# Moving entries, sums, silus and transposes in the scan of a decoder layer

## The chip, the cores and the metric

The kernel runs on one core of a Trainium2 chip, as one launch. The metric is the device time in microseconds (us), median of the runs. The core's engines are TensorE (PE, its weight loads PEld), VectorE (DVE), ScalarE (ACT), GpSimd (POOL) and the queue of SyncE (SP), which issues DMAs. Each works through its own instructions in order; they meet at semaphores.

## What is computed

One decoder layer over x of shape (32, 128, 128) in float32: a Mamba block, a cross-attention on a context and a mixture of experts, with a layernorm behind each. Only the first two matter here:

```python
xr = x @ W_in;  xs, res = split(xr)
u  = silu(causal_conv4(xs) + conv_b)                 # per channel
delta = softplus((u @ W_x)[..., :64] @ W_dt + b_dt)
h_t = exp(delta_t * A) * h_(t-1) + delta_t * B_t * u_t   # the scan, 256 x 16 states
y  = (sum_n h * C + u * D) * silu(res)
x  = layernorm(x + y @ W_out)
x  = layernorm(x + attention(x, ctx, ctx, mask))     # 16 heads of 8, rotary, causal
x  = layernorm(x + moe(x))                           # 8 experts, top 2
```

## The kernel before

The 32 sequences are taken in G = 8 blocks m = 0 to 7 of four sequences, 512 tokens each. In the loop over m (TensorE lines 1623 to 1716, ScalarE 764 to 841, VectorE 1117 to 1190, GpSimd 537 to 568) every block goes through a scan and then through an attention. Work of neighbouring blocks is woven in: parts(m) gives w = m - 1 (routing of the previous block), e = m + 1 (step size, B, C, keys and first scan steps of the next) and c = m + 2 (projection, convolution and gate of the one after). c exists in blocks 0 to 5 and e in blocks 0 to 6. Nothing plans the order at run time: each engine's order is written out by hand, by the loop index k = 1 to 15 within the scan and line by line behind it.

The scan has 16 steps (the code's units) k. For a step, TensorE forms its inputs in PSUM (entries, L1425, 32 small products), ScalarE the decays (decay, L662, four exponentials) and VectorE runs the scan (states, L956, about 2.2 us); GpSimd multiplies the states by C (times_c, L496). States lie in a ring of eight places, so step 8 may overwrite the place of step 0 only when the first sum has read it. TensorE adds four steps at a time into y_ps: y_add(m, 0) to y_add(m, 3) (L1447), here the first, second, third and last sum. In iteration k TensorE first issues the entries of step k + 1, ScalarE the decays of step k + 2, and VectorE the scan of step k; after that come the other pieces of that iteration.

Woven into the scan for block c: x_t and x_in (transposes of x and their copy), conv (L1354) into bank 6, its copy conv_out (L604), the taps on VectorE (taps_in, L922, three for each half h), and the gate's projection res (L1360) with its copy res_out (L608). All of these share PSUM bank 6, so conv of half 1 waits for the taps of half 0, and res for all taps. For block e: B's transposes (b_columns) and the transposes of delta times u (du_t, L1402, two banks r = 0 and 1, copied by duT_out, L655); GpSimd has step_sum, step_times_u and step_resets. In blocks from 2 on GpSimd also issues scatters (L528) between its products.

Behind the scan: the queries are projected (queries), rotated and added on VectorE (rope_q L1004, add_q L1009), the last product with C runs on VectorE (last_times_c L961), and ScalarE copies x1T (x1_in L691) and writes the keys by heads (own_k L682, needs the third sum). The scores of sequence t come in two halves (scores(g, t, 0), scores(g, t, 1), L1520 and L1527): the first needs the query and the own keys, the second for t = 0 the gated y (gated L977), which needs the last sum. VectorE takes the maxima (L1014) and ScalarE the exponentials (exps L703, two groups of eight). first_out, first_stats, ln_scale1 (L669, L671) and first_norm (L998) are the first layernorm; x1_t, queries and rope_q follow for the second pair of sequences; keys and rope_k (L1467, L972) for block e.

ScalarE's silu needs another function table than exp and ln; preload_act_table_set loads one (silus, L610 to L616).

Of the kernel before, what the change touches and what calls it, by code (L numbers as in the profile page):

```python
# [44 lines left out]
def build(nc, a, out):  # L45
    ctx = ExitStack()
    with ctx:
# [533 lines left out]
        def _(act):  # L581
# [11 lines left out]
            def u_silu(c, h):  # L593
                at(act, "taps_sb", 6 * c + 3 * h + 3)
                A(u[:, c % 2, h, :], u[:, c % 2, h, :], ACT.Silu, bias=conv_b[:, h:h + 1]).then_inc(s["u_sb"], 1)
# [11 lines left out]
                at(act, "res_ps", 2 * c + h + 1)  # L607
                A(sres[:, c % 3, h, :], bank[6], ACT.Copy).then_inc(s["res_sb"], 1)  # L608

            def silus(c):  # L610
                nc.scalar.preload_act_table_set("silu_and_others")
                for h in range(2):
                    u_silu(c, h)
                at(act, "res_sb", 2 * (c - 2) + 2)
                A(sres[:, c % 3], sres[:, c % 3], ACT.Silu).then_inc(s["sres_sb"], 1)
                nc.scalar.preload_act_table_set("natural_log_exp_and_others")  # L616
# [147 lines left out]
            for m in range(G):  # L764
                w, e, c = parts(m)
                g = m
                for k in range(1, NU):
                    if k + 2 < NU:
                        decay(m, k + 2, range(NQ))
                    if w is not None:  # L770
                        if k == 4:
                            x2_in(w)
                    if c is not None and k == 5:
                        x_in(c, 6)
                    if w is not None and k == 5:
                        logits_out(w)
                    if e is not None:
                        if k == 2:
                            dtl_out(e, 5)
                            c_out(e, 5)  # L780
                    if w is not None and k == 2:
                        ln_scale2(w)
                    if e is not None:
                        if k in (3, 4):
                            step_parts(e, k - 3, 4 + k - 3)
                        if k == 5:
                            step_exp(e, 0)
                            step_exp(e, 1)
                        if k == 6:
                            step_log(e)  # L790
                        if k == 7:
                            btok_out(e, 7)
                    if c is not None:
                        if k == 6:
                            conv_out(c, 0)
                        if k == 9:
                            conv_out(c, 1)
                        if k == 12:
                            res_out(c, 0)
                    if k == 9:  # L800
                        v_out(g)
                    if k == 12:
                        ln_scale1(g, 0)
                if c is not None:
                    res_out(c, 1)
                x1_in(g, 0)
                for j in range(4):
                    own_k(g, j)
                if e is not None:
                    duT_out(e, 0, 6)  # L810
                if c is not None:
                    silus(c)
                if e is not None:
                    duT_out(e, 1, 6)
                exps(g, 0, 0)
                ln_scale1(g, 1)
                exps(g, 0, 1)
                x1_in(g, 1)
                for t in range(S):
                    pT_out(g, t, 0)  # L820
                    if t == S - 1:
                        if e is not None:
                            decay(e, 0, range(2))
                        widen(g, t)
                        if e is not None:
                            decay(e, 0, range(2, NQ))
                    if t + 1 < S:
                        exps(g, t + 1, 0)
                    pT_out(g, t, 2)
                    if t + 1 < S:  # L830
                        exps(g, t + 1, 1)
                if e is not None:
                    decay(e, 1, range(2))
                rdenT_out(g, S - 1)
                if e is not None:
                    decay(e, 1, range(2, NQ))
                    decay(e, 2, range(NQ))
                else:
                    ln_scale2(g)
                    x2_in(g)  # L840
                    logits_out(g)
# [60 lines left out]
        def _(dve):  # L902
# [214 lines left out]
            for m in range(G):  # L1117
                w, e, c = parts(m)
                g = m
                if w is not None:  # L1120
                    normed(w, S - 1)
                for k in range(2, NU):
                    states(m, k)
                    if w is not None:
                        if k == 2:
                            second_stats(w)
                            second_spread(w)
                        if k == 3:
                            second_norm(w)
                    if c is not None and k == 7:  # L1130
                        taps_in(c, 0, 6, (2, 1, 0))
                    if c is not None and k == 9:
                        taps_in(c, 1, 6, (2, 1))
                    if k == 10:
                        gated(g, 0)
                        if c is not None:
                            taps_in(c, 1, 6, (0,))
                    if k == 12:
                        first_stats(g, 0)
                        first_spread(g, 0)  # L1140
                    if k == 13:
                        first_norm(g, 0)
# [191 lines left out]
        def _(pe):  # L1334
# [288 lines left out]
            for m in range(G):  # L1623
                w, e, c = parts(m)
                g = m
                for k in range(1, NU):
# [13 lines left out]
                        x_t(c, 6)  # L1640
                    if k in (4, 5):
                        y_begin(m, k - 4)
                    if k == 5:
                        y_add(m, 0)
                    if k == 8:
                        values(g)
                    if e is not None:
                        if k == 1:
                            low_steps(e, 5)
                        if k == 3:  # L1650
                            step(e, 0, 4)
                            step(e, 1, 5)
                        if k == 6:
                            b_columns(e, 7)
                        if k == 14:
                            du_t(e, 0, 6)
                    if c is not None:
                        if k == 5:
                            conv(c, 0, 6)
                        if k == 8:  # L1660
                            conv(c, 1, 6)
                        if k in (11, 13):
                            res(c, (k - 11) // 2, 6)
                    if k == 11:
                        residual(g, 0)
                        first_out(g, 0)
                    if k == 15:
                        queries(g, 0)
                scores(g, 0, 0)
                if e is not None:  # L1670
                    du_t(e, 1, 6)
                y_add(g, 3)
                residual(g, 1)
                scores(g, 0, 1)
                first_out(g, 1)
                if e is not None:
                    c_t(e, 0)
# [132 lines left out]
```

## Time and profile before

| | |
|---|---|
| runs | 1003.8, 1006.6 and 1008.0 us, median 1006.6 us |
| profiled execution | 1007.6 us, of which its span 1005.8 us |
| busy, share of the span | PE 86%, PEld 56%, DVE 74%, ACT 72%, POOL 57% |
| chain that ended last | PE 42%, ACT 21%, DVE 20%, issue 12%, POOL 3% |
| DMA | 66 MB, mean 66 GB/s |
| granted TensorE clock, mean | 0.957 of full speed |

The span runs from the first to the last instruction. The chain is followed back from the last instruction, at each step to what released it; "issue" is time in which an engine waited for nothing that the profile shows. The eight blocks take about 690 of the 1006 us, the experts and the end most of the rest. A timeline row gives the start in us from the span's start, the length, the engine, the line, the operation, output and inputs by name, a count, and in brackets how long the engine was idle before it and what ended that.

### The profile page before, as it was taken

The page shows a single profiled execution, that of the slowest core. Times are in us where ns is not written, and L with a number is a line of the kernel's source. Part 1 is how long each engine was busy: PE and PEld are TensorE (multiplying, and loading weights), DVE is VectorE, ACT ScalarE, POOL GpSimd, SP SyncE. Part 2 cuts the span into 40 slices and gives each one's busy share as a digit, 9 for nine tenths or more (in the row PEclk, how much of TensorE's full clock was granted, in tenths as well). Part 3 has the DMA queues.
Part 4 walks back from the last instruction along what each step waited for, and adds up shares of the span by engine and source line. Part 5 has one row for each costly group of instructions (what it writes and reads, how often), then busy time and mean ns, then how long its engine had stood idle before and what let it go on. Part 6 is the DMA issues. An engine that isn't in the chain of part 4 may idle for free.

```text
span 1005.8 us, 29419 instructions
## 1 busy us (share of the span) xinstructions
PE 862.5 (86%) x10139; PEld 568.1 (56%) x10140; DVE 742.3 (74%) x1503; ACT 724.7 (72%) x2229; POOL 576.4 (57%) x386
## 2 busy tenths in 40 slices
PE   5588998988899899899989888887918999999997
PEld 2234554554455445445545544543518999999972
DVE  2588788778878977887897896797645666666647
ACT  3687996898799599789969976965814555555556
POOL 2588358629837964973986598395251333333310
PEclk8799999999999999999999999999958999999999
DMA  3426102400610430070051015004041111111144
GB/s 105 113 59 145 35 4 62 109 18 8 164 27 15 105 83 15 12 167 17 14 127 54 15 42 115 8 10 173 10 148 41 47 48 47 48 47 48 47 127 151
DMA packets 68476, 66.10 MB, mean 66 GB/s; under 512 B 9041, under 2 KB 62481, under 8 KB 67985
## 3 DMA queue, kind: packets, MB, share of 16 engines
q1 hardware_dynamic: 63440, 55.58, 21.6%
q0 software_dynamic: 4352, 8.99, 2.6%
q8 instruction: 68, 1.11, 0.5%
q14 instruction: 40, 0.32, 0.1%
q10 hardware_dynamic: 576, 0.10, 0.1%
HBM read 48.51 MB, written 16.13 MB: 64 GB/s over the span
## 4 chain that ended last, share of the span: by engine, by line
PE 42%; ACT 21%; DVE 20%; issue 12%; POOL 3%; DMA 1%; DVEq 0%; SPq 0%; POOLq 0%; ACTq 0%
ACT prob L703 8%; PE pair_a L1727 7%; PE pair_b L1731 7%; DVE prob L956 6%; ACT decays L662 5%; DVE hst L956 5%; PE pair_b L1527 3%; PE bank L1739 3%; PE y_ps L1739 3%; PE bank L1538 3%; DVE u L922 2%; PE pair_a L1559 2%; PE pair_a L1467 2%; PE y_ps L1447 1%; PE y_ps L1527 1%
## 5 line engine op out<-in xcount | busy, mean ns | idle before, releaser
L662 ACT ACTIVATE decays<-w,a_neg 128x256 f32<-128x256 f32 x512 | 218.8, 509 | 47.0 <-DVE prob L956 30.0
L496 POOL TENSOR_TENSOR hst<-hst,c_rep 128x1024 f32<-128x1024 f32 x64 | 151.4, 2374 | 12.2 <-DVE hst L956 11.7
L576 POOL DMA_INDIRECT y<-aoT,dest x72 | 76.9, 1068 | 138.4 <-DVE aoT L1278 134.8
L496 POOL TENSOR_TENSOR prob<-prob,c_rep 128x1024 f32<-128x1024 f32 x56 | 132.2, 2370 | 9.4 <-DVE prob L956 8.9
L528 POOL DMA_INDIRECT xg<-x_all,pos x64 | 65.3, 1021 | 89.9 <-DVE pos L1106 78.7
L703 ACT ACTIVATE prob<-pair_b,nmax 128x128 f32<-128x128 f32 x256 | 90.1, 399 | 2.1 <-DVE nmax L1014 2.1
L703 ACT ACTIVATE prob<-y_ps,nmax 128x128 f32<-128x128 f32 x256 | 90.6, 412 | 0.0
L956 DVE TENSOR_TENSOR_SCAN prob<-decays,pair_b 128x1024 f32<-128x1024 f32 x32 | 72.8, 2275 | 24.0 <-issue 18.6
L1425 PE MATMUL pair_a<-w,du_tok 64*32 64x256 f32 x1792 | 64.2, 395 | 28.8 <-DVE prob L956 15.0
L1425 PE MATMUL pair_b<-w,du_tok 64*32 64x256 f32 x2048 | 71.8, 390 | 19.3 <-DVE prob L956 11.9
L488 POOL TENSOR_TENSOR w<-diag,b_tok 128x1024 f32<-128x1024 f32 x32 | 61.9, 1959 | 37.1 <-ACT b_tok L643 23.1
L1727 PE MATMUL pair_a<-qk,u 128*128 128x128 f32 x592 | 79.9, 279 | 0.0
L1731 PE MATMUL pair_b<-qk,u 128*128 128x128 f32 x592 | 79.2, 277 | 0.0
L849 ACT ACTIVATE zabs<-pair_a 128x512 f32<-128x512 f32 x74 | 44.2, 598 | 46.0 <-PE pair_a L1727 46.0
L1538 PE MATMUL bank<-ident,prob 128*128 128x128 f32 x512 | 70.7, 279 | 5.2 <-ACT pT L713 5.2
L1727 PEld LDWEIGHTS pair_a<-qk,u 128*128 128x128 f32 x592 | 73.6, 196 | 0.0
L1731 PEld LDWEIGHTS pair_b<-qk,u 128*128 128x128 f32 x592 | 73.1, 194 | 0.0
L956 DVE TENSOR_TENSOR_SCAN hst<-decays,pair_b 128x1024 f32<-128x1024 f32 x32 | 72.6, 2270 | 0.5 <-issue 0.3
L956 DVE TENSOR_TENSOR_SCAN prob<-decays,pair_a 128x1024 f32<-128x1024 f32 x32 | 72.7, 2271 | 0.2 <-PE pair_a L1425 0.2
L1538 PEld LDWEIGHTS bank<-ident,prob 128*128 128x128 f32 x512 | 55.1, 140 | 31.3 <-issue 18.4
L1425 PEld LDWEIGHTS pair_b<-w,du_tok 64*32 64x32 f32 x2048 | 32.2, 107 | 59.9 <-DVE prob L956 23.8
L1447 PE MATMUL y_ps<-hst,sum 128*32 128x256 f32 x512 | 64.7, 397 | 0.3 <-POOL prob L496 0.3
(286 smaller groups left out, 2165.2 us busy)
## 6 DMA issues: line engine op xcount, KB each, us to landing
w<-d_dram SPq DMA_DIRECT2D x64, 256.0 KB, 6.5
c_rep<-c_dram SPq DMA_DIRECT2D x64, 128.0 KB, 4.1
qk<-xg SPq DMA_DIRECT2D x79, 65.0 KB
d_dram<-zpos SPq DMA_DIRECT2D x8, 512.0 KB, 3.2
xn<-in_x SPq DMA_DIRECT2D x8, 256.0 KB, 2.9
cn<-in_ctx SPq DMA_DIRECT2D x8, 256.0 KB
mask_b<-in_mask SPq DMA_DIRECT2D x8, 256.0 KB, 3.2
w<-in_w1T SPq DMA_DIRECT2D x1, 2048.0 KB, 8.1
```

What stands on the lines that cost most here:

```text
L488: last = g_.tensor_tensor(b_diag[:, t], diag64[:, :].unsqueeze(1).broadcast_to((P, NST, HK)), b_tok[:, t, :].unsqueeze(2).broadcast_to((P, ...
L496: g_.tensor_tensor(by_state(ring(k)), by_state(ring(k)), c_rep[:, :, toks[r]].rearrange("p q (i t) -> p i q t", i=2), ALU.mult).then_inc(s ...
L528: pool.indirect_dma_start(xg[:, :], bass.IndirectOffsetOnAxis(ap=pos[:, t, k:k + 1], axis=0), x2_all[:, w * S + t, :], None).then_inc(s["s ...
L576: pool.indirect_dma_start(y2[:, :], bass.IndirectOffsetOnAxis(ap=dest[:, b:b + 1], axis=0), ys[:, b % 4, :], None).then_inc(s[f"y_out{b % ...
L662: last = A(by_state(decays[:, k % 3, :])[:, :, q, :], delta_rep[:, b, toks[r]].rearrange("p (i t) -> p i t", i=2), ACT.Exp, scale=a_neg[:, ...
L703: last = A(prob[:, t % 2, c, j, :], bank[2 + c][:, j * L:(j + 1) * L], ACT.Exp, bias=nmax[:, t % 2, h:h + 1], accum_out=den[:, t % 2, h:h ...
L956: v_.tensor_tensor_scan(ring(k), decays[:, k % 3, :], pair(k)[:, :, :].rearrange("p i c -> p (i c)"), 0.0, ALU.mult, ALU.add).then_inc(s[" ...
L1425: last = MM(pair(k)[32 * j:32 * j + 32, i, :].rearrange("p (q y t) -> p q y t", q=NQ, y=2)[:, :, y, :], du_tok[half, r, y, 32 * b:32 * b + ...
L1447: last = MM(y_ps[32 * i:32 * i + 32, r, h * HT:(h + 1) * HT].rearrange("p (i t) -> p i t", i=2), sum32[:, :], by_state(ring(4 * x + i))[:, ...
L1538: last = TR(bank[6 + c % 2][:, j * L:(j + 1) * L], prob[:, t % 2, c, j, :], ident[:, :])
L1727: last = MM(bank[b][:, c * P:(c + 1) * P], w13[:, b, 0, c * P:(c + 1) * P], xsT[:, b, :], start=True, stop=True)
L1731: last = MM(bank[2 + b][:, c * P:(c + 1) * P], w13[:, b, 1, c * P:(c + 1) * P], xsT[:, b, :], start=True, stop=True)
```

## The change

On TensorE the first sum moves from iteration 5 to 6, behind the entries of step 7; B's transposes and the convolution's first half to 7, behind the entries of step 8; its second half from 8 to 9; the gate's projection from 11 and 13 to 12 and 13. ScalarE and VectorE move the matching pieces: the copy of x to iteration 4, the copies of the convolution to 7 and 10, the taps to 8, 10 and 11. Behind the scan the silu of u (with the load of its table) goes ahead of the x1T copy and of the own keys, and the silu of the gate stays behind the first bank of delta times u. The second bank's copy goes between the two groups of exponentials, and its transposes behind the last sum. The second half of the first scores goes ahead of the residual's product, and the first layernorm's two functions behind the second exponentials. No instruction is added or removed.

```diff
--- before.py
+++ after.py
@@ -607,10 +607,12 @@
                 at(act, "res_ps", 2 * c + h + 1)
                 A(sres[:, c % 3, h, :], bank[6], ACT.Copy).then_inc(s["res_sb"], 1)
 
-            def silus(c):
+            def silus_u(c):
                 nc.scalar.preload_act_table_set("silu_and_others")
                 for h in range(2):
                     u_silu(c, h)
+
+            def silus_res(c):
                 at(act, "res_sb", 2 * (c - 2) + 2)
                 A(sres[:, c % 3], sres[:, c % 3], ACT.Silu).then_inc(s["sres_sb"], 1)
                 nc.scalar.preload_act_table_set("natural_log_exp_and_others")
@@ -770,7 +772,7 @@
                     if w is not None:
                         if k == 4:
                             x2_in(w)
-                    if c is not None and k == 5:
+                    if c is not None and k == 4:
                         x_in(c, 6)
                     if w is not None and k == 5:
                         logits_out(w)
@@ -791,9 +793,9 @@
                         if k == 7:
                             btok_out(e, 7)
                     if c is not None:
-                        if k == 6:
+                        if k == 7:
                             conv_out(c, 0)
-                        if k == 9:
+                        if k == 10:
                             conv_out(c, 1)
                         if k == 12:
                             res_out(c, 0)
@@ -803,18 +805,19 @@
                         ln_scale1(g, 0)
                 if c is not None:
                     res_out(c, 1)
+                    silus_u(c)
                 x1_in(g, 0)
                 for j in range(4):
                     own_k(g, j)
                 if e is not None:
                     duT_out(e, 0, 6)
                 if c is not None:
-                    silus(c)
+                    silus_res(c)
+                exps(g, 0, 0)
                 if e is not None:
                     duT_out(e, 1, 6)
-                exps(g, 0, 0)
+                exps(g, 0, 1)
                 ln_scale1(g, 1)
-                exps(g, 0, 1)
                 x1_in(g, 1)
                 for t in range(S):
                     pT_out(g, t, 0)
@@ -1127,14 +1130,14 @@
                             second_spread(w)
                         if k == 3:
                             second_norm(w)
-                    if c is not None and k == 7:
+                    if c is not None and k == 8:
                         taps_in(c, 0, 6, (2, 1, 0))
-                    if c is not None and k == 9:
-                        taps_in(c, 1, 6, (2, 1))
                     if k == 10:
                         gated(g, 0)
                         if c is not None:
-                            taps_in(c, 1, 6, (0,))
+                            taps_in(c, 1, 6, (2, 1))
+                    if c is not None and k == 11:
+                        taps_in(c, 1, 6, (0,))
                     if k == 12:
                         first_stats(g, 0)
                         first_spread(g, 0)
@@ -1640,7 +1643,7 @@
                         x_t(c, 6)
                     if k in (4, 5):
                         y_begin(m, k - 4)
-                    if k == 5:
+                    if k == 6:
                         y_add(m, 0)
                     if k == 8:
                         values(g)
@@ -1650,28 +1653,28 @@
                         if k == 3:
                             step(e, 0, 4)
                             step(e, 1, 5)
-                        if k == 6:
+                        if k == 7:
                             b_columns(e, 7)
                         if k == 14:
                             du_t(e, 0, 6)
                     if c is not None:
-                        if k == 5:
+                        if k == 7:
                             conv(c, 0, 6)
-                        if k == 8:
+                        if k == 9:
                             conv(c, 1, 6)
-                        if k in (11, 13):
-                            res(c, (k - 11) // 2, 6)
+                        if k in (12, 13):
+                            res(c, k - 12, 6)
                     if k == 11:
                         residual(g, 0)
                         first_out(g, 0)
                     if k == 15:
                         queries(g, 0)
                 scores(g, 0, 0)
+                y_add(g, 3)
                 if e is not None:
                     du_t(e, 1, 6)
-                y_add(g, 3)
+                scores(g, 0, 1)
                 residual(g, 1)
-                scores(g, 0, 1)
                 first_out(g, 1)
                 if e is not None:
                     c_t(e, 0)
```

## Rows read from the trace of the kernel before

**Rows 1.** Timeline of VectorE, scan of block 3 (columns as told above):

```profile
325.32 2.29 DVE L956 TENSOR_TENSOR_SCAN prob<-decays,pair_b 128x1024 f32<-128x1024 f32 x1 [2.86 <-issue]
...
329.71 2.28 DVE L956 TENSOR_TENSOR_SCAN hst<-decays,pair_a 128x1024 f32<-128x1024 f32 x1
...
334.39 1.53 DVE L922 SCALAR_TENSOR_TENSOR u<-bank,taps,u 128x508 f32<-128x508 f32 x2 [0.23 <-ACT u L604]
...
344.70 2.29 DVE L956 TENSOR_TENSOR_SCAN hst<-decays,pair_b 128x1024 f32<-128x1024 f32 x1 [0.31 <-issue]
```

**Rows 2.** Timeline of TensorE, the same scan: first sum, convolution, entries 7:

```profile
321.14 0.41 PE L1447 MATMUL y_ps<-hst,sum 128*32 128x256 f32 x2
...
323.01 1.12 PE L1354 MATMUL bank<-xT,w_in 128*128 128x512 f32 x2
...
324.06 1.09 PE L1425 MATMUL pair_b<-w,du_tok 64*32 64x256 f32 x32
```

**Rows 3.** Timeline of ScalarE, opening of the attention of block 3:

```profile
348.55 0.39 ACT L691 ACTIVATE aoT<-bank 128x256 f32<-128x256 f32 x1 [1.46 <-PE bank L1501]
...
350.50 2.56 ACT L682 ACTIVATE hst<-qk,own 128x512 f32<-128x512 f32 x4 [1.57 <-PE y_ps L1447]
...
353.56 1.28 ACT L611 ACT_TABLE_LOAD   x1
...
354.85 1.33 ACT L595 ACTIVATE u<-u,conv_b 128x512 f32<-128x512 f32 x2
...
361.68 0.34 ACT L669 ACTIVATE lnv<-mv,eps_col 128x2 f32<-128x2 f32 x1
...
362.16 0.35 ACT L703 ACTIVATE prob<-y_ps,nmax 128x128 f32<-128x128 f32 x1
...
364.90 0.42 ACT L691 ACTIVATE aoT<-pair_a 128x256 f32<-128x256 f32 x1
```

**Rows 4.** Timeline of ScalarE, scan of block 3: copy of the convolution, decays:

```profile
324.85 0.69 ACT L604 ACTIVATE u<-bank,taps 128x512 f32<-128x512 f32 x1
...
325.42 1.72 ACT L662 ACTIVATE decays<-w,a_neg 128x256 f32<-128x256 f32 x4
```

**Rows 5.** Timeline of GpSimd: step 7 of block 1, step 12 of block 3:

```profile
155.61 2.38 POOL L496 TENSOR_TENSOR prob<-prob,c_rep 128x1024 f32<-128x1024 f32 x1 [2.46 <-DVE prob L956]
...
344.16 2.37 POOL L496 TENSOR_TENSOR hst<-hst,c_rep 128x1024 f32<-128x1024 f32 x1
```

**Rows 6.** Timeline of VectorE, opening of the attention of block 3:

```profile
352.66 0.42 DVE L1009 TENSOR_TENSOR qk<-rotq 128x256 f32<-128x256 f32 x1
...
359.37 1.29 DVE L1014 TENSOR_REDUCE nmax<-y_ps 128x4 f32<-128x512 f32 x2 [1.83 <-PE y_ps L1527]
...
362.29 0.73 DVE L998 TENSOR_SCALAR x<-pair_a,mv,rstd 128x128 f32<-128x128 f32 x2
...
364.67 0.68 DVE L972 TENSOR_TENSOR rotk<-pair_a,rope 128x512 f32<-128x512 f32 x1
```

**Rows 7.** Timelines of GpSimd and VectorE, opening of the attention of block 6:

```profile
607.43 2.35 POOL L496 TENSOR_TENSOR prob<-prob,c_rep 128x1024 f32<-128x1024 f32 x1
...
607.91 0.76 DVE L1004 TENSOR_TENSOR rotq<-bank,rope 128x256 f32<-128x256 f32 x2 [2.96 <-PE bank L1507]
...
608.70 1.37 DVE L1009 TENSOR_TENSOR qk<-rotq 128x256 f32<-128x256 f32 x1
```

**Rows 8.** Timeline of TensorE, opening of the attention of block 3:

```profile
354.26 0.66 PE L1402 MATMUL bank<-ident,zabs 128*128 128x128 f32 x4
...
354.85 0.41 PE L1447 MATMUL y_ps<-hst,sum 128*32 128x256 f32 x2
...
366.34 1.02 PE L1467 MATMUL pair_a<-cT,wkrT 128*128 128x512 f32 x2
```

**Rows 9.** Windows view: length, busy us of PE, PEld, DVE, ACT, POOL, granted clock, DMA:

```profile
340.00:341.00 1.00, 1.00 (x3) 0.48 (x2) 1.00 (x1) 0.00 (x0) 1.00 (x1) 0.50 0.49 186
...
604.00:605.00 1.00, 1.00 (x12) 0.40 (x8) 0.95 (x1) 0.00 (x0) 1.00 (x1) 0.50 1.10 259
```

## The prediction

> **What bounds the kernel now.** I read the page first: VectorE, ScalarE and TensorE are all busy 70 to 90% of the span and the chain of waits changes engine every few us, so no engine's total decides and the stages have to be read one by one. The timelines of blocks 0 to 5 (the only ones with a unit to convolve) are alike; I use block 3, whose step 0 starts at 302.7 and whose successor's at 389.1. In the scan VectorE runs scan after scan with one large hole: step 7 waits 2.86 us [rows 1]. The waits call this "issue", so I looked at what TensorE did: its entries of step 7 start at 324.06, behind the first sum from 321.14 and the convolution from 323.01 [rows 2], and the scan starts 1.26 after its entries do [rows 1, 2]. Two shorter holes follow, 0.23 for the copy of the convolution's second half and 0.31 at step 13 [rows 1]. After the scan ScalarE is the tight engine. It stands idle 1.46 ahead of the copy of x1T and 1.57 ahead of the own keys, and only then loads the silu table, at 353.56 [rows 3], while the exponentials of the first scores wait.
>
> **Entries 7 and 8 forward.** Entries 7 start at 321.14, where the sum stands now, so step 7 may start at 321.14 + 1.26 = 322.40; step 6 ends at 325.32 - 2.86 = 322.46, and the later one counts. The sum follows at 321.14 + 1.09 = 322.23 and takes 1.87 (321.14 to 323.01) [rows 2]; entries 8 start at 324.10 and step 8 at 325.36, since it also overwrites what that sum reads. Step 7 ends at 322.46 + 2.19, so 0.7 of the hole returns in front of step 8. The taps (2.2, the rest of 325.32 to 329.71 [rows 1]) move behind step 8: step 9 starts at 325.36 + 4.39 = 329.75 instead of 331.90, 2.15 earlier. The other two holes should go as well: the second half's copy has a step more, and the residual product at step 11 no longer stands behind the product of the gate, which waits for the last tap. Together 2.15 + 0.23 + 0.31 = 2.7.
>
> What hides the moved work: the convolution now runs from about 325.6 (entries 8, then the transposes of B) to 326.7, and its copy takes 0.69 behind one more step's decays, 1.72 [rows 4], so it ends near 327.4, against 327.55 when step 8 ends. The cover is 0.15 us; each us beyond it is lost one for one, as the taps and all later scans queue behind the wait. x_in goes one step earlier on ScalarE, ahead of the second pair of parts of the step size, for nothing, as the decays of step 7 stay in time. The SP queue isn't passed by anything, and no DMA moves.
>
> **What is late next: GpSimd.** It has its own series of products with C, and from block 2 on also four scatters per scan. In block 1 it still waits 2.46 for step 7; in block 3 it runs without a pause, and its product of step 12 starts at 344.16, long after that scan [rows 5]. Three products of 2.35 end at 344.16 + 7.05 = 351.2, whatever VectorE gains. VectorE's next instruction that matters is the addition of the rotated query, two SBUF inputs, 0.42 at 352.66 [rows 6]; 2.7 earlier it would start at 349.96, beside GpSimd's last product. Block 6, where this overlap already occurs, shows the price: there GpSimd's product runs 607.43 to 609.78 and the addition takes 1.37 and ends at 610.07, 0.29 after it [rows 7]. So in blocks 2 to 5 the addition ends at 351.2 + 0.3 = 351.5 instead of 353.08: 1.6 of the 2.7 arrive. In blocks 0 and 1 GpSimd is earlier and 2.7 arrive.
> The Trainium skill's page "SBUF — State Buffer", section "SBUF: two separate sides", states this as a rule against the change: a VectorE instruction with two SBUF inputs and a GpSimd one that reads SBUF hold a pair of ports exclusively, and the second waits for the whole of the first. The 1.37 in place of 0.42 agrees; without rule and row the sum would be the first rival's.
>
> **Silu, second bank, exponentials.** Of ScalarE's old order, 1.28 (load) + 1.33 (two silus) [rows 3] go ahead of the x1T copy, where 1.46 is idle now and the scan's gain gives the rest; I cost them at nothing. If the gate's second copy came late they would delay the own keys by up to 2.6. The transposes of the second bank go behind the last sum, so that sum starts 0.59 earlier (354.26 to 354.85) [rows 8]. In blocks 2 to 5 the second scores and their maxima are therefore 1.6 + 0.6 = 2.2 earlier, from 359.37 to 357.2 [rows 6]; their first half takes 0.65, so the second exponentials start at 357.9 instead of 362.16 [rows 3], 4.3 earlier, as ScalarE has by then shed load, silus and (to behind them) the two small functions of the first layernorm.
> This is partly given back. The layernorm's functions now come after those exponentials (2.74 long, 362.16 to 364.90 [rows 3]), at 360.6; 0.61 later VectorE normalises (361.68 to 362.29 [rows 3, 6]), and 2.38 after that it starts the first rotary product of the next keys (362.29 to 364.67 [rows 6]), with the routing and the next maxima between: 363.6, end 364.3. The second key product on TensorE waits for it and then starts at 364.3 instead of 366.34 [rows 8]: 2.0. Second scores, transposes and the rest follow it in order. In blocks 0 and 1 the same steps with 2.7 for 1.6 give 3.1.
> On the table load: the next activation starts 0.01 after the load ends, 353.56 + 1.28 against 354.85 [rows 3]. The Trainium skill's page "ScalarE: Activation LUTs", section "What ACT_TABLE_LOAD costs", counts a drain of 1.38 us as well for a switch; no such gap shows here. With it, the own keys would slip by about 1.1, hidden behind GpSimd in blocks 2 to 5 and paid in two, and the sum would be some 2 us higher.
>
> **Blocks 6 and 7** have no convolution. They lose their step 7 hole too, but their third sum and query addition hang on GpSimd and the clock [rows 7]; I take 0, and keep for the range up to 1.9 each, the width of an entry block and half a sum.
>
> **The clock.** TensorE is granted half its speed (1.2 of 2.4 GHz) in short stretches after it has been idle for a while: in block 3 around 340 to 343, where only gate and residual products run, in block 6 around 600 to 606, across the third sum [rows 9]. After the change TensorE is idle in smaller pieces between steps 10 and 14. Bounds: at best the drops vanish, at worst one slides onto entries 15 and the third sum and costs about 1 us per block, as the sum (1.87) doubles and GpSimd's 351.2 hides the other part. I take 0, since the present drops of these blocks leave no wait on VectorE above 0.31.
>
> **Sum.** 2 x 3.1 + 4 x 2.0 = 14.2. The profiled execution took 1007.6 (span 1005.8 and 1.8 around it): 993.4. The runs shown have a median of 1006.6, 1.0 lower, so I say 993.
>
> **Rivals.**
> *GpSimd does not hold the addition* (its products turn out faster, or the overlap is shorter than in block 6): six blocks gain 3.1, 18.6, giving 989. For it: the margin is 1.3 us. Against: the row of block 6.
> *The wait only moves.* The convolution's copy misses its 0.15 us and step 9 waits for it, so the scan gains little and what is left is the sum's 0.6 in each block: 1007.6 - 3.6 = 1004. For it: the thin cover. Against: missing it by 0.5 costs only 0.5. The same time results if step 7 did not wait for TensorE at all and the change did not do what it says.
> *Low clock over the third sum in most blocks*, as block 6 has it: there the rotary product waits 2.96 [rows 7]. Four blocks at 2.96 give back 11.8: 1005.
> *Slower:* the low clock holds from the third sum through the last one. Price: 2.96 and, for the last sum at half speed, another 1.87, 4.8 a block; from 14.2 / 6 = 2.4 a block on the change loses. All six: 1007.6 - 14.2 + 28.8 = 1022. Against: TensorE is nearly without idle time through the last sum in these blocks.
>
> **How the numbers follow.** Forecast 0.66 (990 to 999); GpSimd no hindrance 0.15; the wait only moves 0.07; clock on the third sum 0.07; slower 0.05. The lower end takes six blocks at 3.1 and half of what blocks 6 and 7 could give, 987; the upper one the 6 us of the clock and an uncovered part of the copy, 1000. About 0.5%, 5 us, can be told from no change: the first two cases are faster by more than that, the third and fourth within it, with a little of the first.
>
> **What would show it.** Right: step 7 without a wait and step 8 with about 0.7; taps behind step 8 without a wait; in blocks 2 to 5 the query addition near 1.4 to 1.7 us long and ending 0.3 after GpSimd's last product, in blocks 0 and 1 at 0.42; second exponentials some 4 us nearer to step 0, the second key product only 2. Wrong: a wait of the taps for ScalarE, own keys waiting for silus, 0.50 in the clock across the third sum, or periods of blocks 0 and 1 no shorter than those of 2 to 5.

## The result, and the profile after

The changed kernel takes **1001.4 us** (median of 9 runs, 998.2 to 1006.5) against 1006.6 before: a ratio of 0.9955, 95% interval 0.9936 to 0.9974. The forecast was 993, range 987 to 1000. The profiled execution took 1001.4 as well, its span is 999.7 (1005.8 before), and the mean granted clock 0.960 (0.957 before).

Between the two profiled executions the span shrinks by 6.1 us (the medians differ by 5.2). That is less than half of the 14.2 forecast, and it doesn't lie where it was forecast. Starts of the blocks (step 0 of the scan, from VectorE's timeline) give their periods, in us, with those of the runs told of below:

| block | 0 | 1 | 2 | 3 | 4 | 5 | 6 |
|---|---|---|---|---|---|---|---|
| before | 82.23 | 85.49 | 86.01 | 86.44 | 86.22 | 86.06 | 84.30 |
| after | 79.52 | 82.89 | 86.53 | 87.44 | 86.40 | 86.27 | 84.72 |
| after, TensorE kept busy | 79.49 | 82.86 | 84.88 | 84.74 | 84.69 | 84.72 | 86.22 |
| after, three scatters moved | 79.50 | 82.87 | 83.42 | 83.44 | 83.43 | 83.44 | 84.31 |
| the same, addition delayed | 79.53 | 82.88 | 86.46 | 87.42 | 86.31 | 86.27 | 83.52 |
| the same, delayed and kept busy | 79.50 | 82.87 | 84.76 | 84.75 | 84.77 | 84.77 | 82.29 |
| three moved, layernorm in the middle | 78.84 | 81.80 | 82.58 | 82.58 | 82.57 | 82.58 | 82.77 |

Blocks 0 and 1 gain 2.7 and 2.6 (forecast 3.1 each). Blocks 2 to 5 gain nothing; they lose 1.9 together (forecast: gain 8.0). Block 6 loses 0.4. Another 3.1, for which nothing was forecast, came outside these periods: 0.6 ahead of block 0, where the two kernels don't differ, and 2.5 behind the start of block 7. 1.7 of the latter lie in the experts' first tiles, which the change leaves alone and around which the stretch at half clock is shorter (24.5 us against 31).

In the scan of block 3 all went nearly as forecast. VectorE's timeline, against [rows 1]:

```profile
317.02 2.29 DVE L959 TENSOR_TENSOR_SCAN prob<-decays,pair_b 128x1024 f32<-128x1024 f32 x1
319.91 2.29 DVE L959 TENSOR_TENSOR_SCAN hst<-decays,pair_a 128x1024 f32<-128x1024 f32 x1 [0.60 <-PE pair_a L1428]
322.11 2.28 DVE L925 SCALAR_TENSOR_TENSOR u<-bank,taps,u 128x508 f32<-128x508 f32 x3
336.37 2.25 DVE L959 TENSOR_TENSOR_SCAN hst<-decays,pair_b 128x1024 f32<-128x1024 f32 x1
```

Step 7 waits for nothing, step 8 for 0.60 (forecast 0.7), the taps and step 13 for nothing. (In block 0 step 7 still waits 0.52.) ScalarE's opening, against [rows 3], holds load and silus ahead of the own keys, and these start without a wait:

```profile
339.12 1.28 ACT L611 ACT_TABLE_LOAD   x1
340.41 1.33 ACT L595 ACTIVATE u<-u,conv_b 128x512 f32<-128x512 f32 x2
341.66 0.36 ACT L693 ACTIVATE aoT<-bank 128x256 f32<-128x256 f32 x1
342.14 2.56 ACT L684 ACTIVATE hst<-qk,own 128x512 f32<-128x512 f32 x4
```

Then GpSimd holds the addition, as forecast: VectorE's instruction lasts until GpSimd's product is through (below, this is the hold). GpSimd's timeline and VectorE's, against [rows 5 to 7]:

```profile
343.44 2.34 POOL L496 TENSOR_TENSOR prob<-prob,c_rep 128x1024 f32<-128x1024 f32 x1
```

```profile
344.30 1.77 DVE L1012 TENSOR_TENSOR qk<-rotq 128x256 f32<-128x256 f32 x1
...
351.84 0.69 DVE L980 TENSOR_TENSOR sres<-y_ps,sres 128x512 f32<-128x512 f32 x1 [2.33 <-PE y_ps L1450]
...
354.50 1.29 DVE L1017 TENSOR_REDUCE nmax<-y_ps 128x4 f32<-128x512 f32 x2 [1.96 <-PE y_ps L1530]
...
358.64 0.73 DVE L1001 TENSOR_SCALAR x<-pair_a,mv,rstd 128x128 f32<-128x128 f32 x2 [0.98 <-ACT rstd L673]
```

The addition takes 1.77 instead of 0.42 and ends at 344.30 + 1.77 = 346.07, 0.29 after GpSimd's product (343.44 + 2.34 = 345.78). Counted from step 0 that is 48.75; forecast was 351.5 - 302.7 = 48.8. Up to here the prediction holds to a tenth. What it did not follow is TensorE, which waits for this addition. Its timeline, against [rows 8]:

```profile
343.77 0.59 PE L1523 MATMUL pair_b<-mbias,identb 128*128 128x512 bf16 x2 [0.30 <-DVE prob L959]
346.12 2.08 PE L1530 MATMUL pair_b<-hst,qk 32*128 32x512 f32 x4 [1.77 <-DVE qk L1012]
348.13 0.64 PE L1450 MATMUL y_ps<-hst,sum 128*32 128x256 f32 x2
...
351.71 1.12 PE L1405 MATMUL bank<-ident,zabs 128*128 128x128 f32 x4
...
361.86 1.10 PE L1470 MATMUL pair_a<-cT,wkrT 128*128 128x512 f32 x2 [0.25 <-DVE rotk L975]
```

TensorE is idle for 1.77 us (1.75 to 1.88 in the four blocks), and the windows view (columns as in [rows 9]) shows what follows:

```profile
344.00:345.00 1.00, 0.36 (x2) 0.00 (x0) 0.97 (x2) 1.00 (x3) 1.00 (x1) 1.00 1.13 233
345.00:346.00 1.00, 0.00 (x0) 0.00 (x0) 1.00 (x2) 1.00 (x2) 0.79 (x1) 1.00 1.14 215
346.00:347.00 1.00, 0.88 (x2) 0.51 (x4) 1.00 (x2) 0.98 (x2) 0.00 (x0) 0.58 1.12 229
...
352.00:353.00 1.00, 1.00 (x5) 0.56 (x4) 0.54 (x1) 0.14 (x1) 0.97 (x2) 0.50 0.47 138
```

From shortly behind 346 to 353 the granted clock is 0.50, that is 1.2 GHz, over the first scores (2.08 instead of 1.13), the last sum (0.64 a product instead of 0.41, 3.6 in all instead of 1.9) and the second bank (1.12 instead of 0.66 [rows 8]). In blocks 2, 4 and 5 such a stretch stands over the last sum for 4 us. Before, block 3's stretch lay in the scan [rows 9], where it cost little: the period of block 2, which had no such stretch, was 0.4 shorter. In block 1, where GpSimd is in time, none appears after the change:

```profile
174.85 1.13 PE L1530 MATMUL pair_b<-hst,qk 32*128 32x512 f32 x4 [0.48 <-DVE qk L1012]
176.02 0.41 PE L1450 MATMUL y_ps<-hst,sum 128*32 128x256 f32 x2
```

So the second maxima of block 3 come 57.18 after step 0 instead of the 54.5 forecast (357.2 - 302.7), and the second key product at 64.54 instead of 61.6. **Theory:** the scatters make GpSimd late, its last product holds the query addition, the hold leaves TensorE idle, and the idle piece halves its clock over the sums that follow. **Rivals:** the clock answers to what TensorE does earlier in the scan; the hold alone costs it; or the new order of the opening does, above all the layernorm's functions behind the second exponentials, for which VectorE now waits 0.98 (row 358.64).

### The profile page after: what moved, and what is told of

It is laid out like the page before. It is cut to its first block, busy times and chain, and to the rows that moved or that the text cites. A ratio compares the mean times of both kernels' runs of the same rounds, so it can differ in the third digit from the quotient of the medians.

```text
span 999.7 us, 29419 instructions
## 1 busy us (share of the span) xinstructions
PE 862.1 (86%) x10139; PEld 565.0 (57%) x10140; DVE 746.6 (75%) x1503; ACT 726.7 (73%) x2229; POOL 576.3 (58%) x386
## 4 chain that ended last, share of the span: by engine, by line
PE 49%; DVE 21%; ACT 12%; issue 12%; POOL 5%; DMA 1%; DVEq 0%; SPq 0%; POOLq 0%; ACTq 0%
ACT prob L705 8%; PE pair_a L1730 7%; PE pair_b L1734 7%; DVE hst L959 6%; PE y_ps L1450 4%; DVE prob L959 4%; PE bank L1742 3%; PE y_ps L1742 3%; PE pair_b L1530 3%; PE bank L1541 3%; PE pair_a L1428 2%; PE pair_b L1428 2%; PE y_ps L1530 2%; DVE u L925 2%; PE pair_a L1562 2%
## 5 line engine op out<-in xcount | busy, mean ns | idle before, releaser
L488 POOL TENSOR_TENSOR w<-diag,b_tok 128x1024 f32<-128x1024 f32 x32 | 61.9, 1960 | 34.3 <-ACT b_tok L645 22.5
L1450 PE MATMUL y_ps<-hst,sum 128*32 128x256 f32 x512 | 70.4, 423 | 5.4 <-POOL prob L496 5.0
L1428 PE MATMUL pair_a<-w,du_tok 64*32 64x256 f32 x1792 | 61.2, 381 | 14.5 <-DVE hst L959 8.6
L1450 PE MATMUL y_ps<-prob,sum 128*32 128x256 f32 x512 | 70.4, 424 | 0.0
```

Of the source, the lines that this page charges most:

```text
L488: last = g_.tensor_tensor(b_diag[:, t], diag64[:, :].unsqueeze(1).broadcast_to((P, NST, HK)), b_tok[:, t, :].unsqueeze(2).broadcast_to((P, ...
L1428: last = MM(pair(k)[32 * j:32 * j + 32, i, :].rearrange("p (q y t) -> p q y t", q=NQ, y=2)[:, :, y, :], du_tok[half, r, y, 32 * b:32 * b + ...
L1450: last = MM(y_ps[32 * i:32 * i + 32, r, h * HT:(h + 1) * HT].rearrange("p (i t) -> p i t", i=2), sum32[:, :], by_state(ring(4 * x + i))[:, ...
```

## The experiments

**The two halves of the change, each alone.** First the scan's moves with the old opening, then the new opening with the old scan.

> The changed kernel with the opening of the attention as it was before: load and silus behind the own keys, second bank of delta u ahead of the last sum, second scores behind the residual product, layernorm's functions between the exponentials. Only the moves within the scan are left. Theory: no wait at step 7; blocks 0 and 1 gain about 2.5 us each; in blocks 2 to 5 the hold, the idle piece of 1.8 us and the half clock over first scores, second bank and last sum are there as well, so these blocks gain nothing or lose up to 2 us: 1002 to 1009. Rival (the order of the opening brings the half clock): full clock over the last sum, blocks 2 to 5 gain 1.6 each: 995 to 997.

> The kernel before with only the opening of the attention changed: load and silus ahead of the own keys, last sum and second scores ahead of the second bank of delta u and the residual product, layernorm's functions behind the second exponentials. The scan keeps its wait of 2.86 at step 7. Theory: no hold (addition 0.42), idle on TensorE ahead of the scores 0.5, clock 1.00 over the last sum; each of blocks 0 to 5 gains what this part is worth alone, 0.4 to 1.5: 998 to 1004. Rival 1 (this order brings the half clock to the last sum): 0.50 there in blocks 2 to 5, 1008 to 1016. Rival 2 (this part is worth nothing): 1006 to 1007.

The scan's moves alone took 1001.7 (in brackets, here and below, the ratio to the kernel before and its 95% interval: 0.9942, 0.9924 to 0.9960), just under the 1002 to 1009 expected. The opening alone took 1007.0 (0.9999, 0.9983 to 1.0015). So the scan carries all of the gain and the half clock too: VectorE's addition is held for 1.74 and TensorE's timeline of that kernel reads

```profile
346.37 1.87 PE L1530 MATMUL pair_b<-hst,qk 32*128 32x512 f32 x4 [1.74 <-DVE qk L1012]
348.17 1.11 PE L1405 MATMUL bank<-ident,zabs 128*128 128x128 f32 x4
349.21 0.64 PE L1450 MATMUL y_ps<-hst,sum 128*32 128x256 f32 x2
```

with the periods of its blocks 2 to 5 at 86.10, 87.31, 86.09 and 86.00. The order of the opening is no cause of it. That order alone is worth nothing, below the 0.4 to 1.5 per block expected: its first exponentials come 3.1 earlier in block 1 (52.19 after step 0 against 55.29), but the second key product only 0.06, since the normalisation waits for ScalarE, here in block 3:

```profile
361.24 0.73 DVE L1001 TENSOR_SCALAR x<-pair_a,mv,rstd 128x128 f32<-128x128 f32 x2 [0.98 <-ACT rstd L673]
```

**TensorE kept busy through the idle piece.**

```diff
+                if k == 0 and t == 0 and 2 <= g < 6:
+                    for i in range(6):
+                        MM(bank[0].rearrange("p (j m) -> p j m", j=4), identb[:, :],
+                           mbias[:, 0, :].unsqueeze(1).broadcast_to((P, 4, L)), start=True, stop=True)
                 if k == 0 and t in (0, 2):
                     at(pe, "q_sb", 2 * g + t // 2 + 1)
```

> The changed kernel, and in blocks 2 to 5 TensorE repeats the mask product six times into a bank that is free there, while it waits for the rotated query in front of the first scores; nothing waits for these products. Theory (the idle piece of 1.77 us that GpSimd's hold leaves on TensorE lets its clock fall over the first scores and the last sum): GpSimd still holds the addition (1.6 to 1.8 us long), but the granted clock stays at 1.00 from 345 to 353 in block 3, the last sum takes 0.4 per product again, the second key product comes some 2 to 3 us earlier, blocks 2 to 5 each shorten by 2 to 3 us: about 991. Rival 1 (the clock falls because of what TensorE does earlier in the scan): the half clock stays, and the products themselves run at half speed and delay the scores: 1001 to 1005. Rival 2 (the hold itself and ScalarE's chain behind it cost the gain, not the clock): full clock, but 999 to 1001.

Measured 996.6 (0.9893, 0.9874 to 0.9911), 4.8 below the changed kernel. The hold is as before (1.74), but the clock stays at 1.00. TensorE's timeline of block 3, which begins at 295.71 here, and its windows:

```profile
342.58 1.46 PE L1526 MATMUL pair_a<-mbias,identb 128*128 128x512 bf16 x6
344.48 1.13 PE L1534 MATMUL pair_b<-hst,qk 32*128 32x512 f32 x4 [0.44 <-DVE qk L1012]
...
345.71 0.41 PE L1450 MATMUL y_ps<-hst,sum 128*32 128x256 f32 x2
```

```profile
344.00:346.00 2.00, 1.46 (x13) 0.56 (x16) 1.92 (x3) 1.79 (x2) 0.50 (x2) 1.00 1.13 221
346.00:348.00 2.00, 2.00 (x36) 1.28 (x28) 1.23 (x3) 1.57 (x9) 2.00 (x2) 1.00 1.00 190
```

Six products that nobody reads save 1.6 to 2.7 us in each of the four blocks, 7.6 in all. The second maxima come 54.50 after step 0, exactly as the prediction had it, the second key product at 61.86. It was more than the 991 expected, as the blocks saved 1.6 to 2.7 and not 2 to 3, and as block 6 got 1.5 longer: its half clock stands 42 to 46 and 49 to 53 us behind step 0, in the changed kernel 38 to 45.

**GpSimd's backlog taken away.** First all four scatters of the scan were moved to where GpSimd is idle for 6.4 us behind its products at L488, which form inputs of the next block.

```diff
-                    if m >= 2 and k < S:
-                        scatter(m - 2, (k,))
...
                     scatter(m - 2, (S + 1,))
+                    scatter(m - 2, range(S))
```

> The changed kernel, with GpSimd's four scatters of a scan (1.03 us each) moved from its first four products to behind the fifth and sixth scatter of the block, where GpSimd is idle for 6.4 us. Theory (scatters make GpSimd late, its late product holds the query addition, the hold leaves TensorE idle, the idle halves the clock): in blocks 2 to 5 the addition takes 0.42 as in blocks 0 and 1, TensorE waits some 0.5 in front of the first scores, the clock stays at 1.00 there, the periods fall from 86.5 to 87.4 to about 83: 985 to 988. Rival 1 (the clock falls by what TensorE does in the scan): addition 0.42, but 0.50 in the clock over the last sum, 996 to 999. Rival 2 (the give-back by the first layernorm behind the second exponentials): full clock, periods near 85, 993 to 996.

Measured 1004.9 (0.9973, 0.9954 to 0.9991): a miss. The addition is 0.42 to 0.43 and the clock 1.00 over the last sum, as the theory has it; yet periods 2 to 5 are 87.50, 85.69, 87.32 and 85.68. The loss moved to the start of the scan. GpSimd's and VectorE's timelines of block 3:

```profile
300.08 2.38 POOL L496 TENSOR_TENSOR hst<-hst,c_rep 128x1024 f32<-128x1024 f32 x1 [8.13 <-DVE hst L958]
```

```profile
300.50 2.04 DVE L1099 TENSOR_TENSOR prk<-rank,oh_all 128x64 f32<-128x64 f32 x1
```

The first scatter had waited for the routing's positions, and so kept GpSimd's first product behind VectorE's routing product (0.22 long). Without it that product comes first and holds the other for 2.04. It is the same hold at another place. TensorE then waits 2.16 or 2.17 for VectorE in each of the four blocks, but the half clock follows in blocks 2 and 4 alone, and these are 1.6 to 1.8 longer than 3 and 5. TensorE's timeline and the windows, block 2 above block 3:

```profile
218.11 0.46 PE L1570 MATMUL bank<-x1b,ident 128*128 128x128 f32 x2 [2.16 <-DVE aoT L1041]
...
305.62 0.46 PE L1570 MATMUL bank<-x1b,ident 128*128 128x128 f32 x2 [2.17 <-DVE aoT L1041]
```

```profile
219.00:221.00 2.00, 2.00 (x3) 0.57 (x2) 1.97 (x6) 0.58 (x2) 1.98 (x2) 0.50 0.00 0
...
307.00:309.00 2.00, 2.00 (x43) 0.98 (x49) 1.83 (x9) 1.01 (x4) 1.98 (x2) 1.00 0.00 0
```

So one and the same wait is followed by the half clock in some blocks and not in others. To get rid of the hold here, the first scatter has to stay:

```diff
-                    if m >= 2 and k < S:
+                    if m >= 2 and k == 0:
                         scatter(m - 2, (k,))
...
                     scatter(m - 2, (S + 1,))
+                    scatter(m - 2, range(1, S))
```

> The changed kernel with three of GpSimd's four scatters of a scan moved to behind the sixth scatter of the block; the first stays ahead of the first product with C, where it keeps that product behind the routing's instructions on VectorE. Theory (backlog by scatters, hold on the query addition, idle TensorE, half clock): GpSimd is 3.1 us earlier at the end of the scan, the addition takes 0.42 in all blocks, no half clock in the opening of the attention nor a longer routing product; periods of blocks 2 to 5 near 83.0 to 83.5: 986 to 989. Rival (blocks 2 to 5 have something else that costs them 1.5 to 2 us against block 1, so the run with the extra products was already at its limit): periods near 84.7: 993 to 996.

Measured 991.6 (0.982, 0.9789 to 0.9851). Blocks 2 to 5 are at 83.42 to 83.44, with 0.42 for the addition, 0.48 or 0.49 of idle time ahead of the first scores and no half clock. TensorE's timeline of block 3:

```profile
343.10 1.13 PE L1531 MATMUL pair_b<-hst,qk 32*128 32x512 f32 x4 [0.48 <-DVE qk L1013]
```

The median is above 986 to 989 for what lies outside the periods: 49.8 ahead of block 0 and 359.7 from block 7 on, against 48.4 and 357.5 in the changed kernel.

**The same three scatters moved in the kernel before.**

> The kernel before, with only the three scatters moved as in the earlier run. Theory (the scatters matter only once VectorE's scan is 2.7 us shorter, since before the change GpSimd's last product ends ahead of the query addition): nothing in blocks 2 to 5, at most 2 us from block 6, where the addition is held: 1004 to 1007. Rival (moving the scatters is a gain by itself, and the change has little part in the 982 thousandths measured with both): 995 or less.

Measured 1005.6 (0.9991, 0.9979 to 1.0004): nothing. GpSimd's lateness costs only once the scan is shorter.

**Idle time without a hold.** On top of the three moved scatters, VectorE does four unused products ahead of the query's (0.35 each); in a second run TensorE also repeats the mask product six times, as above.

```diff
+                if 2 <= g < 6:
+                    at(dve, "q_ps", 4 * g + 2)
+                    at(dve, "k_sb", g + 1)
+                    for i in range(4):
+                        TT(rotk[:, i % 2, toks[i // 2]].rearrange("p (s t) -> p s t", s=2),
+                           bank[7][:, i % 2 * HT:(i % 2 + 1) * HT].rearrange("p (s t) -> p s t", s=2),
+                           rope[:, i % 2, :].unsqueeze(1).broadcast_to((P, 2, L)), ALU.mult)
                 rope_q(g, 0)
```

> The same as the run with three scatters moved, and in blocks 2 to 5 VectorE does four extra rotary products (0.38 each, 1.5 in all, results unused) in front of those of the query, so that TensorE is idle for some 2 us in front of the first scores with no hold by GpSimd. Theory (the idle piece halves the clock, whatever makes it): 0.50 over the first scores and last sum of blocks 2 to 5; each of these blocks pays the 1.5 and another 1.7 to 2.7: 10 to 17 us above the run without the delay, 998 to 1004. Rival (the hold by GpSimd costs it, or the clock answers to what TensorE did earlier in the scan): full clock, 6 us above: 993 to 995.

> The same delay of 1.5 us in blocks 2 to 5, and TensorE repeats the mask product six times meanwhile. Theory: full clock over the last sum, only the delay is paid, 5 to 7 us above the run with three scatters moved: 992 to 995. Rival (the clock is not decided by this piece): as the run with the delay alone.

The delay alone took 1003.4 (0.9937, 0.9910 to 0.9963), with TensorE busy 994.3 (0.9874, 0.9854 to 0.9894). TensorE's timelines of block 3, first with the delay alone:

```profile
346.61 1.99 PE L1537 MATMUL pair_b<-hst,qk 32*128 32x512 f32 x4 [1.75 <-DVE qk L1013]
348.53 0.64 PE L1457 MATMUL y_ps<-hst,sum 128*32 128x256 f32 x2
```

```profile
344.23 1.13 PE L1541 MATMUL pair_b<-hst,qk 32*128 32x512 f32 x4 [0.45 <-DVE qk L1013]
345.46 0.41 PE L1457 MATMUL y_ps<-hst,sum 128*32 128x256 f32 x2
```

With no hold at all (the addition takes 0.43 in both), 1.75 us of idle time bring back the half clock, and the periods of the changed kernel to a tenth (table). With TensorE busy each block pays 1.3 for the delay and no more. The hold itself costs as much: the changed kernel with TensorE kept busy is 1.3 to 1.5 a block above the run with three scatters moved. The clock costs 1.5 to 2.7 more. So the hold alone is out as the cause, and so is the scan's earlier work alone.

That the idle piece by itself decides is not shown. At this place the clock fell in all twelve blocks that had 1.74 to 1.88 of idle time (the changed kernel, the scan's moves alone, the delay alone), and in none of the twelve with 0.38 to 0.55 (the two runs with TensorE busy, three scatters moved). But it did not fall behind the 2.17 shown above, nor behind 2.14 in the scan of block 2 before the change; and in block 7 of the run told of next it fell over the last sum, where the waits just ahead were 0.70 and 0.48. What else decides stays open.

**The layernorm's functions in the middle of the second exponentials**, again with the three scatters moved:

```diff
-            def exps(g, t, k):
+            def exps(g, t, k, mid=None):
...
                 for h in range(8 * k, 8 * k + 8):
                     c, j = divmod(h, 4)
+                    if mid and h == 8 * k + 4:
+                        mid()
...
-                exps(g, 0, 1)
-                ln_scale1(g, 1)
+                exps(g, 0, 1, lambda: ln_scale1(g, 1))
```

> The same as the run with three scatters moved, and the two small functions of the first layernorm go between the two halves of the second exponentials instead of behind them. Theory (the change's opening gives its gain back because these functions came behind the second exponentials, where VectorE's normalisation waits 0.98 for them): the wait falls below 0.2, the second key product comes 0.6 to 1.0 earlier, the periods of blocks 0 to 6 shorten by 0.4 to 1.0: 3 to 7 us below the run with three scatters moved. Rival (the later half of the second exponentials, 0.6 later, is what the next step waits for): within 1 us of it.

Measured 980.5 (0.9733, 0.9712 to 0.9755), 11 below the run without it and more than the 3 to 7 expected. By blocks it is 0.7 to 1.1 in each of 0 to 5 and 1.5 in block 6, 6.7 in all. The rest is 1.4 ahead of block 0, where these kernels don't differ, and 3.1 from block 7 on, where block 7 has the same edit and the half clock falls at other places as well; how much of the 3.1 is the edit's stays open. VectorE's wait of 0.98 is gone, and the second key product comes 1.09 earlier (59.47 after step 0 against 60.56):

```profile
347.87 0.71 DVE L1003 TENSOR_SCALAR x<-pair_a,mv,rstd 128x128 f32<-128x128 f32 x2
```

**Blocks 6 and 7, and the experts' first tiles**, on top of that: more mask products ahead of the first scores of these two blocks (12 and 3), then also 55 ahead of the wait for the table of tiles.

> The run with three scatters moved and the layernorm's functions between the halves, and in blocks 6 and 7 TensorE repeats the mask product (12 times and 3 times) in front of the first scores. Theory: the half clock over the last sums of blocks 6 and 7 (588 to 591.5 and 666.5 to 670) goes, as in blocks 2 to 5: 1.5 to 2.5 us each, 976 to 978. Rival (what follows in these blocks waits for something else): within 1 us of 980.

> The same, and TensorE repeats the mask product 55 times before it waits for the table of tiles in front of the experts, where it was idle 16.7 us and then ran its first tiles for 7 us at half clock. Theory: full clock for the first tiles, another 2 to 4 us: 973 to 975. Rival (the first tiles wait for weight copies and loads): no change against the run without these products.

Measured 976.8 (0.9715, 0.9700 to 0.9730) and 976.4 (0.9708, 0.9694 to 0.9721). The first lies where it was expected, but not for the reason given. Period 6 falls by 0.8 (82.77 to 81.95), not by 1.5 to 2.5; the last sums of both blocks are at 0.39 a product, but the half clock now stands in their scans (578 to 582 and 660 to 664). The kernel before, timed beside each run, was itself 1.9 faster this time, so by the ratios the gain is 1.8 and not 3.7. The 55 products bought nothing measurable, where 973 to 975 was expected: they ended 3.2 ahead of the first tiles, and the half clock stood over these again (727 to 734.5). Whether full clock would help there stays open. With 976.4, 3% below the kernel before, this is the fastest version that was run.

## Why the prediction was wrong

- **Entries 7 and 8 forward: right.** Blocks 0 and 1 reach the query addition 2.2 and 2.6 earlier after step 0, blocks 2 to 5 2.5 to 3.0 (forecast 2.7). Block 0 keeps a wait of 0.52 at step 7, and the 0.31 at step 13 stood in block 3 alone, so the others gain a little less. The cover of 0.15 was enough: the taps wait nowhere.
- **GpSimd late next: right** in cause and place, to 0.05 us; the price was 1.3 to 1.5 a block where the prediction's numbers give 1.1 (2.7 less 1.6). The rival without a hold fell. The Trainium skill's page "SBUF — State Buffer", section "SBUF: two separate sides", which the prediction cites for this, agrees with both rows: 1.77 for 0.42, and 2.04 for 0.22 where the scatters were all moved.
- **Silu and table load at nothing: right.** The own keys wait for nothing (342.14), and the silus start 0.01 after the load ends (339.12 + 1.28 against 340.41). The drain of 1.38 us that the Trainium skill's page "ScalarE: Activation LUTs", section "What ACT_TABLE_LOAD costs", counts does not show here either.
- **Second exponentials and what is given back.** At full clock the second key product of block 3 comes at 61.86 where 61.6 was forecast, so the chain was right there; its worth was too high. Block 3 stood for four blocks, but its period was the longest of them (86.44 against 86.01 to 86.22): at full clock blocks 2 to 5 gain 1.1 to 1.7 instead of 2.0. Of the 0.4 that the opening should add in blocks 0 and 1, block 0 has 0.5 and block 1 nothing (with the scan's moves alone their periods are 80.05 and 82.92). Six blocks then give 5.3 + 5.7 = 11.0, not 14.2: the sum was too high by 3 without the clock.
- **The step that failed: the clock.** "I take 0, since the present drops of these blocks leave no wait on VectorE above 0.31." The present drops said nothing of where the next ones would fall. The prediction put the addition at 1.4 to 1.7 long and did not go on to TensorE, which waits for it: 0.49 of idle time became 1.77, at a place where the last sum follows, and the half clock came to stand over that sum in all four blocks. It cost 7.6 in blocks 2 to 5. With the 3 above this is what parts the 14.2 from the 3.4 that blocks 0 to 5 really gained; that the span shrank by 6.1 is owed to the 3.1 outside the periods, with which the prediction did not reckon: luck. The slower rival took in the right place ("through the last one") and was set at 0.05 with the reason that TensorE is nearly without idle time there; the prediction's own hold is what made that untrue. Of its 4.8 a block the 1.87 for the last sum was near the 1.6 to 2.7 measured; the 2.96 for the third sum did not come.
- **The Trainium skill's** page "TensorE: Matmul & The Clock Gate", section "HAM oscillation — how this bites in real kernels", tells of a kernel whose short bursts of products, each behind a wait, fell back to the low rate round after round and paid for it each time. Blocks 2 to 5 of the changed kernel agree, though the waits there were for DMAs and longer: one wait in each, 1.75 to 1.88 long, and the half clock in each. Blocks 3 and 5 of the run with all four scatters moved do not: they wait 2.17 and keep the full clock.
- **Blocks 6 and 7 at 0**: block 6 lost 0.4. The 2.5 from block 7 on was not foreseen; its larger part is a shorter low stretch of the clock, which no run here ties to the change.

## What to carry to other kernels

When a wait is forecast to grow on one engine, follow it to the engine that waits for that one: here an idle piece of 1.8 us on TensorE cost 1.6 to 2.7 a block through its clock, more than the 1.3 of the wait itself, and a few products that nobody reads, put into the idle piece, bought that back. One such piece is no proof of a fall, as other places of these kernels show; read the clock behind it from the windows. Before work is taken out of an engine's queue, ask what its wait kept in order: the first scatter was a fence between two engines. A gain ahead of a chain is worth what the chain passes on: two small functions of 0.6 us together had to go where their reader waits, not behind the long exponentials.

## What was not expected of the hardware

Before the change block 3 had its stretch at half clock 37 to 41 us behind step 0 and paid 0.4 or less; after it stretches of the same 4 us, 49 to 54 behind step 0 in blocks 2, 4 and 5, cost 1.6 to 1.7 each, and the one of 7 us in block 3 cost 2.7. The place made it dear, and in block 3 the length too. The same wait of 2.17 at the same place was followed by the half clock in two blocks and not in two others. A GpSimd product of 2.38 us stretched a VectorE instruction on 64 elements a partition from 0.22 to 2.04: so short an instruction paid for most of the product.
